# VectorE's subtraction for the low edge part, cut in two halves around the low message part

## What was changed

`edge_low` works on one of the two halves (512 columns each) of `edge[:, slot]`. The first half stands where the whole stood, the second behind `message_low`. `s_elo` counts two for each group, and TensorE's edge product waits for both in every group, as does the load that reuses the edge buffer.

```diff
-                after(sp, s_elo, n - 4)
+                after(sp, s_elo, HALVES * (n - 4) + HALVES - 1)
...
-            def edge_low(it, u):
+            def edge_low(it, u, h):
                 body, slot, n, _, _ = visit(it, u)
 
-                after(dve, s_ehi, n)
-                nc.vector.tensor_tensor(edge_lo[:, slot % 2], edge[:, slot], edge_hi[:, slot % 2].bitcast(F32),
+                if h == 0:
+                    after(dve, s_ehi, n)
+                nc.vector.tensor_tensor(edge_lo[:, slot % 2, h], edge[:, slot, h], edge_hi[:, slot % 2, h].bitcast(F32),
                                         ALU.subtract).then_inc(s_elo, 1)
...
-                    edge_low(it, u + 2)
+                    edge_low(it, u + 2, 0)
                     message_low(it, u)
+                    edge_low(it, u + 2, 1)
...
             for u in range(2):
-                edge_low(0, u)
+                for h in range(HALVES):
+                    edge_low(0, u, h)
...
-                        edge_low(it, u + 2)
+                        edge_low(it, u + 2, 0)
                         message_low(it, u)
+                        edge_low(it, u + 2, 1)
...
-                if isinstance(n, int) and n < 2:
-                    after(pe, s_elo, n)
+                after(pe, s_elo, HALVES * n + HALVES - 1)
```

## The computation

```
h  = relu(layernorm(x))
eq = h @ Wq + bq;  ek = h @ Wk + bk;  e = efeat @ We + be
m  = relu(eq[dst] + ek[src] + e)
ft = segment_sum(m, dst)
out = x + ft @ Wr + br
```

## Where the time went without the edit

| what | value |
| --- | --- |
| time, median of 3 runs | 1127.38 us (1126.44 to 1129.05) |
| the profiled execution's own time, its span | 1127.15 us, 1125.3 us |
| TensorE matmul busy | 1085.7 us (96%) |
| VectorE busy | 952.0 us (85%) |
| ScalarE busy | 855.8 us (76%) |
| GpSimd busy | 843.3 us (75%) |
| granted TensorE clock, mean | 0.998 |

### Its profile

How to read it: one execution, slowest core, us unless ns; L and a number is a source line. 1 busy time by engine, 2 the same in 40 slices (tenths; PEclk the granted TensorE clock), 3 DMA queues, 4 the chain that set the end, 5 groups by cost and what they waited for, 6 DMA issues and landing times.

```text
span 1125.3 us, 28375 instructions
## 1 busy us (share of the span) xinstructions
PE 1085.7 (96%) x9170; PEld 1063.5 (95%) x9170; DVE 952.0 (85%) x1425; ACT 855.8 (76%) x1373; POOL 843.3 (75%) x947
## 2 busy tenths in 40 slices
PE   8989999999999999999999999999999999999997
PEld 8989999999999999999999999999999999998997
DVE  7878888888888888888888888888888888887886
ACT  7968877777777777777777778777787777876774
POOL 8877777777777777777777777777777777777773
PEclk9999999999999999999999999999999999999999
DMA  9889999999999999999999899999898998998882
GB/s 299 267 241 304 288 281 275 286 276 288 278 282 285 278 285 278 280 282 276 287 277 280 284 272 288 274 283 285 271 290 274 285 287 273 288 278 268 265 252 86
DMA packets 170744, 308.88 MB, mean 274 GB/s; under 512 B 30568, under 2 KB 116981, under 8 KB 170661
## 3 DMA queue, kind: packets, MB, share of 16 engines
q1 hardware_dynamic: 130212, 198.57, 53.4%
q0 software_dynamic: 39888, 108.97, 35.8%
q10 hardware_dynamic: 560, 0.52, 0.1%
HBM read 280.99 MB, written 26.95 MB: 274 GB/s over the span
## 4 chain that ended last, share of the span: by engine, by line
POOL 72%; issue 24%; PE 1%; DVE 1%; ACT 1%; DMA 1%; POOLq 0%; ACTq 0%; DVEq 0%; SPq 0%
POOL k_rows L714 69%; POOL hn L641 1%; PE p_sum L1360 0%; POOL window_cols L592 0%; DMA src_idx<-in_src_lanes 0%; POOL edge L654 0%; PE p_edge L1360 0%; ACT k_rows L784 0%; ACT hn L757 0%; PE p_sum L1476 0%; DVE stats L1002 0%; PE p_turn L1380 0%; DVE m_lo L1193 0%; DMA k_rows<-k_table,idx 0%; POOL norm L619 0%
## 5 line engine op out<-in xcount | busy, mean ns | idle before, releaser
L714 POOL DMA_INDIRECT k_rows<-k_table,src_idx x796 | 764.1, 960 | 242.8 <-issue 242.8
L1360 PE MATMUL p_edge<-we_hi,edge_hi 128*128 128x256 f32 x1662 | 471.7, 284 | 28.6 <-DVE m_lo L1193 27.3
L1360 PE MATMUL p_edge<-we_hi,edge_lo 128*128 128x256 f32 x1662 | 461.3, 278 | 0.0
L1360 PE MATMUL p_edge<-we_lo,edge_hi 128*128 128x256 f32 x1662 | 460.0, 277 | 0.0
L1184 DVE TENSOR_TENSOR p_edge<-p_edge,k_rows 128x1024 f32<-128x1024 f32 x208 | 256.1, 1231 | 153.5 <-DMA k_rows<-k_table,src_idx 112.8
L866 ACT ACTIVATE m_hi<-p_edge 128x1024 fp32r<-128x1024 f32 x208 | 213.8, 1028 | 204.6 <-DVE p_edge L1184 204.6
L1360 PEld LDWEIGHTS p_edge<-we_hi,edge_hi 128*128 128x128 f32 x1662 | 313.4, 189 | 46.6 <-ACT pick L858 21.4
L1360 PEld LDWEIGHTS p_edge<-we_lo,edge_hi 128*128 128x128 f32 x1662 | 314.3, 189 | 0.0
L1360 PEld LDWEIGHTS p_edge<-we_hi,edge_lo 128*128 128x128 f32 x1662 | 312.1, 188 | 0.0
L1159 DVE TENSOR_TENSOR edge_lo<-edge,edge_hi 128x1024 fp32r<-128x1024 f32 x208 | 253.5, 1219 | 0.0
L1193 DVE SCALAR_TENSOR_TENSOR m_lo<-p_edge,m_hi 128x1024 fp32r<-128x1024 f32 x208 | 253.3, 1218 | 0.0
(11 more groups left out here) (159 smaller groups left out, 1111.2 us busy)
## 6 DMA issues: line engine op xcount, KB each, us to landing
edge<-in_edges SPq DMA_DIRECT2D x208, 512.0 KB, 5.2
rel_row<-rel_table SPq DMA_DIRECT2D x208, 96.0 KB
q_win<-q_table SPq DMA_DIRECT2D x416, 48.0 KB
k_rows<-k_table,src_idx POOLq DMA_INDIRECT x796
q_table<-hn SPq DMA_DIRECT2D x46, 256.0 KB
pre<-in_x SPq DMA_DIRECT2D x55, 128.0 KB, 3.7
out_rows<-pre SPq DMA_DIRECT2D x55, 128.0 KB, 1.7
k_table<-k_rows SPq DMA_DIRECT2D x23, 256.0 KB, 3.5
```

What stands on the lines that cost most here:

```text
L714: nc.gpsimd.indirect_dma_start(out=k_rows[:, slot, j, :], out_offset=None, in_=k_table, in_offset=bass.IndirectOffsetOnAxis(ap=offsets, ax ...
L1360: ins = nc.tensor.matmul(target, a(h), b[:, h, :], start=(start and h == 0 and n == 0), stop=(stop and h == HALVES - 1 and n == 2))
```

## Timing with the edit

Change in run time: +0.73%.

The changed kernel took 1136.71 us (1135.25 to 1138.08, 6 runs) against 1128.20 us (1126.44 to 1130.88, 6 runs) for the kernel before: a ratio of 1.0073, 95% interval 1.0058 to 1.0088. It is slower by 0.7%, 8.5 us. The span of the profiled execution went from 1125.3 to 1135.2 us.

A forecast was written before the change was run, and what follows sets the result against it. GpSimd's gathers were taken to bound the edge stage at 5.06 us per group; VectorE's extra 0.24 us fits its idle time, leaving about 0.25 us once at the end: 1127.6 us, range 1125.9 to 1129.4, chance of same 0.88.

The forecast's parts named there:

- The step that failed: GpSimd's gathers in the edge stage: the loop keeps its 5.06 us per group, since GpSimd itself sets the addition's time.
- the same sum: GpSimd's busy plus issue time over its gathers: (764.1 + 242.8) / 796 = 1.265 us each, 5.06 us for four.
- VectorE's step: VectorE's work per group: loses about 0.24 us to the split and a new wait, fitting into 0.74 us of idle.
- TensorE's start: TensorE's edge product: waits for both low parts, so starts about 0.24 us later, with over 2 us left before its reading.
- The way to the other side: TensorE, busy in 96% of the span, keeps 0.24 us in each of 208 groups: 50 us, 1177 us; slower had chance 0.08.
- The end: After the loop: TensorE's later product shows once, as about 0.25 us.
- Two misreadings without effect: VectorE's addition of gathered rows: its 153.5 us of idle before it read as waiting for GpSimd, whose next gathers it releases.

## Review

### Why the prediction was wrong

It forecast 1127.6 us and no change; measured were 1136.71 us against 1128.20.

**The main cause.** The second halves of the subtraction run across the start of GpSimd's gathers, and a gather that starts while VectorE runs an operation with two SBUF operands stands still until that operation ends. Gathers that started inside the subtraction for `edge_lo` lost 10.2 us before and 18.7 us after, 8.5 us more, and the kernel became 8.5 us slower. Taking one operand of the second half from PSUM instead (so that it no longer makes the low part), with the same length, place and waits, gave 1126.05 us, 0.35% faster than before the change. An added subtraction of two SBUF tiles that no engine waits for held 205 of 205 gathers and gave 1211.11 us; a maximum over one tile in its place held none of 205. (That kernel still took 1166.21 us: with the longer step `edge_lo` itself came to run across gathers and held them up for 45.0 us.) In the six profiles 748 gathers are lengthened by over 0.03 us, and 0.04 us behind the start of each VectorE runs an operation that reads two SBUF tensors.

**The step that failed** is that the loop keeps its 5.06 us for the four gathers of a group, whatever VectorE does. By the same sum it took (772.2 + 243.0) / 796 * 4 = 5.10 us in the changed kernel. The prediction took the mean length of a gather, 0.960 us, as fixed, because the row showed no wait but issue. The wait is inside the instruction, where idle time does not show it: GpSimd's idle time before these gathers was 242.8 to 244.3 us in the kernel before, the changed one and all four experiments. The trace of before had the sign: the median was 0.946 us, the mean 0.960 and the maximum 1.966, so 11.2 us of waiting already stood in the gathers' busy time. The Trainium skill, page "SBUF — State Buffer", section "Who interferes with whom", says that a VectorE instruction with two SBUF inputs contends with a GpSimd instruction that reads SBUF. The counts above agree: 205 of 205 with two inputs, 0 of 205 with one. By that section it is the order of issue that decides who blocks. The trace agrees for the gathers: one of the changed kernel that started 0.05 us ahead of a half subtraction took its ordinary 0.95 us. It does not show the converse: that half took 0.69 us, and the 397 of the 416 halves that started while a gather ran had a median of 0.684 us, the 19 others 0.683.

**VectorE's step, right.** It was to grow by 0.24 us per group. VectorE's busy time rose from 952.0 to 984.2 us and its idle time ahead of the low message part from 0.0 to 17.6 us, together 0.24 us per group. Its idle time before the addition fell from 153.5 to 113.3 us, 0.19 us per group, while the group itself became 0.04 us longer.

**TensorE's start, right.** The low message part was to start 0.36 us earlier and the product 0.24 us later. From the addition's start, `m_lo` began after 2.71 us before (501.88 to 504.59) and after 2.32 us in the changed kernel (602.35 to 604.67). What TensorE waits for ended after 3.93 us before (`m_lo`, 504.59 + 1.22) and after 4.15 us (second half, 605.82 + 0.68). That this costs nothing in the loop was right too: with one operand of the second half taken from PSUM, TensorE waits just so, and the kernel took 1126.05 us.

**The way to the other side, wrong.** The prediction's strongest rival was that TensorE never makes up its later start, 50 us. The kernel did become slower, but by another way, which stood in no term.

**The end, about right.** The later product was to show once, as 0.25 us. From the start of the last gather to the end of the span it was 16.5 us before (1108.8 to 1125.3) and 16.9 us after (1118.3 to 1135.2).

**Two misreadings without effect.** The addition for group n was said to wait for the gathers of group n+2. The semaphore also counts the four gathers of `x` rows made earlier, so it waits for those of group n+1; the addition ends about 9 us before the gather that it releases. And all of VectorE's 153.5 us of idle time before the addition was read as waiting for GpSimd, where the row puts 112.8 us to the gathers, 0.54 us per group; the 0.24 us fit into that too.

### What to carry to other kernels

Where GpSimd issues indirect gathers and bounds the loop, look at the spread of their durations, not at their idle time alone: a mean above the median was, here, waiting that no idle row shows. Moving or cutting a VectorE operation with two SBUF operands moves it against those gathers; place it just behind a gather's start, short enough to end before the next, or let it read one operand from PSUM where the data is there. An operation that no engine waits for can cost as much as one on the critical path: the added subtraction made the kernel 81 us slower.

### What the runs showed of the hardware

A gather that starts inside a subtraction with two SBUF operands is lengthened by what is left of that subtraction, less 0.03 to 0.05 us in the changed kernel. There a half lengthened no gather that had started ahead of it, or within 0.03 us behind its start. What the gather wants at its start, presumably its 128 row numbers in SBUF, no trace shows. The effect adds up: what the gathers took above their 0.946 us, summed over an execution, was 8.1 us with the second half's operand from PSUM, 11.2 before, 15.3 with both halves ahead of the low message part, 19.9 in the changed kernel, 48.8 with the extra maximum and 94.5 with the extra subtraction. The times stood at 0.9965, 1, 1.0026, 1.0073, 1.0316 and 1.0713 of before, so each us of waiting is close to one us of time.
